# Attention numerators on one core: one accumulated sum per head in TensorE's bank, in place of two halves added by VectorE

## The chip, the cores and the metric

The kernel runs on one NeuronCore of a Trainium2 chip. The metric is the device time of one execution in microseconds (us), as the median of several runs. The time before is 2403.99 us (3 runs, 2402.54 to 2404.85).

## What is computed

The reference is one transformer block on 8 sequences of 2048 rows of 512, in float32:

```python
t_omega = einsum('bhnd,dm->bhnm', t, omega)            # q and k, 16 heads of 32, 128 features
q_prime = exp(t_omega - 0.5 * sum(t * t))              # the same for k_prime
denominator = einsum('bhnm,bhm->bhn', q_prime, k_prime.sum(2))
k_v = einsum('bhnm,bhnd->bhmd', k_prime, v)
numerator = einsum('bhnm,bhmd->bhnd', q_prime, k_v)
out = (numerator / (denominator + 1e-06)) @ Wout + bout
x = layernorm(x + out)
x = layernorm(x + x @ weight.T + pooled(x) @ disha)
```

A numerator and its denominator come from one product here: `k_v` has a 33rd column, the sum of the key features, so that 128 features times 33 columns give 32 numerators and one denominator for each head and row.

## The kernel before

**Tiles and chunks.** The 16384 rows are worked in 32 chunks of 512 rows, 4 chunks (c) to a sequence (b). Keys and values of a chunk are turned into features and summed into `k_v` over the 4 chunks of a sequence; the queries of the same sequence are worked one sequence later, so that in most of the program one chunk of keys and one chunk of queries are worked side by side. A chunk of queries has the number j (0 to 31).

**High and low halves.** TensorE multiplies 16-bit numbers here. Each operand is split into a high half and a low half (the difference), and a product is made of three: high by high, high by low, low by high. `kv_both` holds for each head 33 high columns and beside them 33 low ones, in bfloat16; `q_feat_hi` and `q_feat_lo` are the two halves of the query features.

**Order.** Five instruction streams (PE, ACT, DVE, POOL, SP) are unrolled and each follows an order of steps written out by hand (ORDER for most chunks, ORDER_LAST, ORDER_Q and ORDER_END at the end, and so on). In `QP2 FF3'. NM1 FF3' VP1. AT0 NM2` a step with a quote belongs to the chunk before, and a step with a point is the first half of twelve matmuls. ACT takes the steps in PE's order, DVE in the same order moved back by a few places (DVE_LAGS), or by an estimate of readiness at the end. Each engine waits for counting semaphores only.

**The step NM (lines 579 to 617, 713 to 718, 871 to 894).** A chunk of queries has 8 units NM0 to NM7: unit i is row tile i//2 and heads 0 to 7 or 8 to 15. For each of 8 heads TensorE multiplies the high features by the high and low columns at once (66 columns, line 609) and the low features by the high columns (33, line 614), which it adds onto the first 33. A bank has room for 15 pieces of 33 columns, so the eighth head (WIDE is 7) sums its three products in one place (lines 609, 612 and 614). ScalarE then copies the seven low pieces out of the bank into `nm_l` (line 717, semaphore nm_low), and VectorE adds bank and copy into `nm_f` (line 881, nm_sum). After nm_sum the bank is free, and TensorE's next unit, which writes the same bank, may start. VectorE then adds a small number to the 8 denominators (line 884), takes the reciprocal (887), and multiplies the numerators into `attn` (891, semaphore normed). TensorE transposes `attn` in the steps AT, which wait for normed.

**The last four chunks of queries** (j from 28, where `alone(b, c)` holds) have no keys beside them. There the three products of each head are summed in one place for all eight heads (lines 609, 612, 614 with 33 columns each), the units alternate between two banks, nothing is copied or added, and VectorE divides from the bank.

**The batch's end.** KFIN0 and KFIN1 (lines 845 to 870) are VectorE's steps that finish `k_v` after each sequence. POOL adds a bias to rows of x behind NM0, NM2, QF12 and NM4 (line 976).

Of the kernel before, what the change touches and what calls it, by code (L numbers as in the profile page):

```python
# [22 lines left out]
F32 = mybir.dt.float32  # L23
F16 = mybir.dt.float16
BF16 = mybir.dt.bfloat16
ALU = mybir.AluOpType
# [3 lines left out]
H, M = 16, 128  # L30
# [10 lines left out]
WV = W1 + DH  # L41
WN = W1 + W1
WIDE = 7
# [114 lines left out]
def build(nc, xt, x, wqkv, bqk, bv, wout, bout, omega, wffn, disha, out):  # L158
    ctx = ExitStack()
    with ctx:  # L160
        def sb(name, shape, dt):
            return ctx.enter_context(nc.sbuf_tensor(name, shape, dt))
# [23 lines left out]
        v_both = sb("v_both", [P, TPC, H, WV], F16)  # L186
        kv_both = sb("kv_both", [P, H, WN], BF16)
        kv_hi, kv_lo = kv_both[:, :, 0:W1], kv_both[:, :, W1:WN]

        q_feat = sb("q_feat", [P, H, HALF], F32)  # L190
        q_feat_lo = sb("q_feat_lo", [P, H, HALF], BF16)
        den = sb("den", [P, 2, 8], F32)
        nm_f, nm_l = (sb(f"nm_{s}", [P, 8, W1], F32) for s in "fl")
        attn = sb("attn", [P, D], F32)
# [63 lines left out]
        def units(bank):  # L258

            return bank[:, 0:(WIDE + 8) * W1].rearrange("p (u w) -> p u w", w=W1)  # L260

        LAST_Q = CPB * (B - 1)
        names = """wk_hi wk_lo wv_hi wv_lo wq_hi wq_lo wo_hi wo_lo wf_hi wf_lo xk_hi xk_lo pool_const dve_const setup kp_done vp_done kn_done kf_done kv_done
            k_hi k_sq k_lo v_hi_done v_lo_done kn_hi kn_lo k_exp kfl kfin fin_a fin_b fin_l fin_c nm_low nm_sum k_stacked
            qp_done qn_done qf_done nm_done at_done wo_done yt_done ff_done q_hi q_sq q_lo qn_hi qn_lo
# [40 lines left out]
        def alone(b, c):  # L306

            return CPB * b + c >= CPB * B
# [124 lines left out]
        def _(pe):  # L433
# [57 lines left out]
            def step(b, c, kind, i, what):  # L491
# [91 lines left out]
                elif kind == "NM":  # L583
# [5 lines left out]
                    if bank is bank_kf:  # L589
                        wait(pe, "k_exp", 16 * B * CPB)  # L590
                    if alone(b, c):
                        wait(pe, "nm_sum", 8 * LAST_Q)
                        wait(pe, "yt_lo_done", TPC * LAST_Q)
                        wait(pe, "normed", 8 * j + max(i - 1, 0))
                    else:
                        wait(pe, "nm_sum", 8 * j + i)
                        if i == 0 and j > 0:
                            wait(pe, "yt_lo_done", TPC * j - 1)
                        if i == 4:
                            wait(pe, "yt_lo_done", TPC * j + 1)  # L600
                        if j == LAST_Q - 1 and i == 6:
                            wait(pe, "at_lo_done", TPC * j + 3)
                    for hl in range(8):
                        h = 8 * u + hl
                        hh = G * (h % HPG) + h // HPG
                        pos = slice(P * (t % 2), P * (t % 2 + 1))
                        at = W1 * hl if alone(b, c) else WN * hl
                        width = WN if hl < WIDE and not alone(b, c) else W1
                        nc.tensor.matmul(bank[:, at:at + width], q_feat_hi[:, hh, pos], kv_both[:, h, 0:width],  # L609
                                         start=True, stop=False, skip_group_check=True)  # L610
                        if width == W1:
                            nc.tensor.matmul(bank[:, at:at + W1], q_feat_hi[:, hh, pos], kv_lo[:, h, :],
                                             start=False, stop=False, skip_group_check=True)
                        last = nc.tensor.matmul(bank[:, at:at + W1], q_feat_lo[:, hh, pos], kv_hi[:, h, :],  # L614
                                                start=False, stop=True, skip_group_check=True)
                    last.then_inc(S["nm_done"], 1)
# [30 lines left out]
        def _(act):  # L647
# [24 lines left out]
            def step(b, c, kind, i, what):  # L672
# [36 lines left out]
                elif kind == "Z":  # L709
                    wait(act, "rstd2", TPC * j + i + 1)  # L710
                    nc.scalar.activation(rows[:, i, :], bank_of(b, c, "FF", i)[:, :], ACT.Identity, bias=shift[:, i % 2:i % 2 + 1],
                                         scale=rstd[:, i % 2:i % 2 + 1]).then_inc(S["z_done"], 1)
                elif kind == "NM" and not alone(b, c):
                    m = 8 * j + i + 1
                    wait(act, "nm_done", m)
                    wait(act, "nm_sum", m - 1)
                    nc.scalar.activation(nm_l[:, 0:WIDE, :], units(bank_nm_of(b, c, i))[:, 1::2, :],
                                         ACT.Copy).then_inc(S["nm_low"], 1)
                elif kind == "AT":
                    wait(act, "at_done", TPC * j + i + 1)  # L720
                    wait(act, "wo_done", TPC * j + i - 1)
                    nc.scalar.activation(at_hi[:, i % 2, :, :], bank_of(b, c, kind, i)[:, :].rearrange("p (k n) -> p k n", k=KB),  # L722
                                         ACT.Copy).then_inc(S["at_hi_done"], 1)
                elif kind == "YT":
                    wait(act, "yt_done", TPC * j + i + 1)
                    wait(act, "ff_done", TPC * j + i - 1)
                    nc.scalar.activation(yt_hi[:, i % 2, :, :], bank_of(b, c, kind, i)[:, :].rearrange("p (k n) -> p k n", k=KB),
                                         ACT.Copy).then_inc(S["yt_hi_done"], 1)
# [5 lines left out]
        def _(dve):  # L734
# [3 lines left out]
            v.memset(minus_half[:, :], -0.5).then_inc(S["dve_const"], 1)  # L738
            v.memset(nm_l[:, WIDE, :], 0.0).then_inc(S["dve_const"], 1)
            v.memset(v_both[:, :, :, DH:W1], 1.0).then_inc(S["dve_const"], 1)  # L740
            v.memset(omega_s[96:98, :], WS).then_inc(S["dve_const"], 1)
            dve.wait_ge(S["dve_const"], 5)
            for j in range(HPG):
# [24 lines left out]
            v.memset(ones[:, :], 1.0 / D).then_inc(S["dve_const"], 1)  # L768
            dve.wait_ge(S["dve_const"], 12)
            v.tensor_tensor(omega_s[64:96, :], omega_f[64:96, :], omega_s[64:96, :],  # L770
# [43 lines left out]
            def step(b, c, kind, i, what):  # L814
# [56 lines left out]
                elif kind == "NM":  # L871
# [3 lines left out]
                    wait(dve, "normed", m - 1)  # L875
                    if alone(b, c):
                        sums = units(bank_nm_of(b, c, i))[:, 0:8, :]
                    else:
                        sums = nm_f
                        wait(dve, "nm_low", m)  # L880
                        v.tensor_tensor(nm_f[:, :, :], units(bank_nm_of(b, c, i))[:, 0::2, :], nm_l[:, :, :],  # L881
                                        ALU.add).then_inc(S["nm_sum"], 1)
                        wait(dve, "nm_sum", m)
                    v.tensor_scalar(den[:, 0, :], sums[:, :, DH:W1].rearrange("p h o -> p (h o)"), DEN_EPS,
# [79 lines left out]
        def _(pool):  # L964
# [4 lines left out]
                                    ).then_inc(S["pool_const"], 1)  # L969
            pool.wait_ge(S["dve_const"], 5)  # L970

# [57 lines left out]
```

## Time and profile before

| what | value |
|---|---|
| median of 3 runs | 2403.99 us |
| the profiled execution's own time | 2400.88 us |
| its span in the trace | 2399.1 us |
| mean granted clock of TensorE | 0.998 of full speed |
| TensorE busy (PE) | 2346.4 us |
| VectorE busy (DVE) | 1970.5 us |
| ScalarE busy (ACT) | 1268.3 us |
| GpSimd busy (POOL) | 281.7 us |

The profiled execution is 3.1 us shorter than the median of the runs; its span is 1.8 us shorter than its own time. Matmuls are pipelined: a matmul's own duration (0.18 us for 33 columns) is its way through the array, and what it costs the stream is the distance from its start to the start of the next one.

### The profile page before, as it was taken

Reading aid. Unit: us, or ns where it says so; the run is one execution under the profiler, and the core shown is the slowest. Engines: PE = TensorE matmul, PEld = TensorE weight load, DVE = VectorE, ACT = ScalarE, POOL = GpSimd, SP = SyncE. Lnnn points to the kernel's source line nnn. Section 1 sums busy time; section 2 is a strip of 40 time slices with the busy share of each in tenths; the row PEclk is TensorE's granted clock in tenths of the full one; section 3 lists DMA queues with packets and bytes.
Section 4 is the critical chain, followed back from the end, with each engine's and each line's share of the span. In section 5 each row is a group of like instructions: output and inputs, shape, how many; then the busy total and the mean of one; then the engine's idle time right before and its main releaser. Section 6 shows DMA issues by size and latency. Waiting matters only on the chain.

```text
span 2399.1 us, 55277 instructions
## 1 busy us (share of the span) xinstructions
PE 2346.4 (98%) x21224; PEld 1327.3 (55%) x21224; DVE 1970.5 (82%) x4007; ACT 1268.3 (53%) x2281; POOL 281.7 (12%) x390
## 2 busy tenths in 40 slices
PE   8999999999999999999999999999999999999998
PEld 4545555555555555555555555555555555555554
DVE  6778887888888888887888878888878888778776
ACT  4555555555555555555555555555555555555443
POOL 0001111001111011111011110111110111101221
PEclk9999999999999999999999999999999999999999
DMA  6332332333323323323323233233233232332231
GB/s 209 89 81 64 108 83 79 94 85 90 103 71 95 94 69 106 96 66 99 90 81 108 72 90 95 75 100 98 65 105 90 73 108 74 88 77 59 72 103 49
DMA packets 160277, 213.11 MB, mean 89 GB/s; under 512 B 19376, under 2 KB 119824, under 8 KB 156048
## 3 DMA queue, kind: packets, MB, share of 16 engines
q1 hardware_dynamic: 159440, 208.53, 31.4%
q8 instruction: 170, 2.79, 0.5%
q10 hardware_dynamic: 576, 1.05, 0.1%
q14 instruction: 91, 0.75, 0.1%
HBM read 73.19 MB, written 33.55 MB: 44 GB/s over the span
## 4 chain that ended last, share of the span: by engine, by line
PE 80%; DVE 13%; issue 4%; ACT 2%; SPq 0%; DMA 0%; DVEq 0%; POOL 0%; POOLq 0%; ACTq 0%
PE bank_y L459 23%; PE bank_a L459 21%; PE bank_x L459 11%; PE bank_kf L524 4%; PE bank_qf L578 4%; PE kv_ps L550 3%; DVE q_feat_lo L843 3%; PE bank_nm L609 3%; PE bank_x L626 2%; DVE k_feat_lo L836 2%; PE bank_nm L626 1%; DVE stats L788 1%; PE kv_ps L556 1%; PE bank_nm L614 1%; PE bank_x L486 1%
## 5 line engine op out<-in xcount | busy, mean ns | idle before, releaser
L706 ACT ACTIVATE q_feat<-bank_qf 128x512 f32<-128x512 f32 x512 | 305.7, 597 | 183.0 <-PE bank_qf L578 182.7
L696 ACT ACTIVATE k_feat<-bank_kf 128x512 f32<-128x512 f32 x512 | 306.0, 598 | 171.1 <-PE bank_kf L524 140.1
L836 DVE TENSOR_TENSOR k_feat_lo<-k_feat 128x512 bf16<-128x512 f32 x512 | 365.1, 718 | 14.4 <-ACT k_feat L696 14.0
L843 DVE TENSOR_TENSOR q_feat_lo<-q_feat 128x512 bf16<-128x512 f32 x512 | 351.0, 693 | 15.8 <-ACT q_feat L706 13.2
L987 POOL TENSOR_TENSOR rstd<-mean_var,minus_half 128x1 f32<-128x1 f32 x128 | 70.7, 552 | 1658.9 <-DVE mean_var L919 1658.9
L976 POOL TENSOR_TENSOR rows<-rows,bias_out 128x512 f32<-128x512 f32 x128 | 165.7, 1305 | 441.6 <-DMA rows<-x 441.6
L524 PE MATMUL bank_kf<-omega_s,stack_k 98*128 98x128 f16 x1920 | 185.8, 219 | 3.1 <-ACT k_feat L696 2.7
L550 PE MATMUL kv_ps<-v_both,k_feat 128*128 128x65 f16 (+1 forms) x2048 | 181.6, 190 | 6.7 <-DVE k_feat_lo L836 5.8
L578 PE MATMUL bank_qf<-stack_q,omega_s 98*128 98x256 f16 x960 | 183.7, 272 | 1.2 <-ACT q_feat L706 1.2
L556 PE MATMUL kv_ps<-v_both,k_feat_lo 128*128 128x33 f16 x2048 | 182.8, 179 | 0.0
L524 PEld LDWEIGHTS bank_kf<-omega_s,stack_k 98*128 98x128 f16 x1920 | 136.1, 97 | 77.6 <-issue 23.5
L550 PEld LDWEIGHTS kv_ps<-v_both,k_feat 128*128 128x128 bf16 x2048 | 153.3, 97 | 44.8 <-DVE k_feat_lo L836 9.2
L799 DVE SCALAR_TENSOR_TENSOR t_lo_k<-bank_a,bias_qk,t_hi_k 128x512 f16<-128x512 f32 x119 | 89.3, 751 | 97.3 <-ACT squares_k L669 97.3
L556 PEld LDWEIGHTS kv_ps<-v_both,k_feat_lo 128*128 128x128 bf16 x2048 | 142.6, 96 | 30.8
L459 PE MATMUL bank_y<-wout_lo,at_hi 128*128 128x512 f16 x512 | 152.2, 379 | 0.0
L459 PE MATMUL bank_x<-xt_hi,wqkv_lo 128*128 128x512 f16 x512 | 151.8, 378 | 0.0
L609 PE MATMUL bank_nm<-kv_both,q_feat 128*128 128x66 bf16 (+1 forms) x1920 | 138.8, 188 | 12.2 <-DVE nm_f L881 5.9
L609 PEld LDWEIGHTS bank_nm<-kv_both,q_feat 128*128 128x128 bf16 x1920 | 126.7, 97 | 35.1 <-issue 14.6
L799 DVE SCALAR_TENSOR_TENSOR t_lo_q<-bank_x,bias_qk,t_hi_q 128x512 f16<-128x512 f32 x128 | 95.8, 748 | 60.9 <-ACT squares_q L669 60.7
L664 ACT ACTIVATE t_hi_q<-bank_x,bias_qk 128x512 f16<-128x512 f32 x128 | 88.1, 688 | 106.6 <-PE bank_x L459 103.8
L614 PE MATMUL bank_nm<-kv_both,q_feat_lo 128*128 128x33 bf16 x1920 | 143.1, 178 | 0.0
L722 ACT ACTIVATE at_hi<-bank_x 128x512 f16<-128x512 f32 x83 | 49.6, 597 | 173.9 <-PE bank_x L626 173.9
(206 smaller groups left out, 5189.6 us busy)
## 6 DMA issues: line engine op xcount, KB each, us to landing
rows<-x SPq DMA_DIRECT2D x128, 256.0 KB, 2.9
out<-rows SPq DMA_DIRECT2D x128, 256.0 KB, 2.1
xt_f<-xt SPq DMA_DIRECT2D x31, 1024.0 KB, 5.0
stack_k<-t_hi_k SPq DMA_DIRECT2D x240, 128.0 KB, 2.4
stack_q<-t_hi_q SPq DMA_DIRECT2D x240, 128.0 KB, 2.4
stack_k<-t_lo_k SPq DMA_DIRECT2D x120, 128.0 KB, 2.4
stack_q<-t_lo_q SPq DMA_DIRECT2D x120, 128.0 KB, 2.4
stack_q<-t_hi_k SPq DMA_DIRECT2D x16, 128.0 KB, 2.5
```

Of the source, the lines that this page charges most:

```text
L459: last = nc.tensor.matmul(bank[:, :], lhs, rhs, start=n == 0, stop=n == 11)
L524: last = nc.tensor.matmul(bank_kf[:, M * jj:M * (jj + 1)], stack_of("k", kA)[0:STACK, g, jj, P * t:P * (t + 1)], omega_s[0:STACK, :], star ...
L550: nc.tensor.matmul(o[:, at:at + width], hi, v_both[:, t, h, 0:width], start=c == 0 and t == 0 and h % 8 == 0, stop=False, skip_group_check ...
L556: last = nc.tensor.matmul(o[:, at:at + W1], lo, v_both[:, t, h, 0:W1], start=False, stop=end, skip_group_check=True)
L578: last = nc.tensor.matmul(bank_qf[:, HALF * e:HALF * (e + 1)], omega_s[0:STACK, :], stack_of("q", j)[0:STACK, hh % G, hh // G, HALF * half ...
L609: nc.tensor.matmul(bank[:, at:at + width], q_feat_hi[:, hh, pos], kv_both[:, h, 0:width], start=True, stop=False, skip_group_check=True)
L614: last = nc.tensor.matmul(bank[:, at:at + W1], q_feat_lo[:, hh, pos], kv_hi[:, h, :], start=False, stop=True, skip_group_check=True)
L696: nc.scalar.activation(k_feat[:, i % 2, :], bank_kf[:, :], ACT.Exp, scale=1.0 / WS).then_inc(S["k_exp"], 1)
L706: nc.scalar.activation(q_feat[:, 2 * pair:2 * pair + 2, :], bank_qf[:, :].rearrange("p (e n) -> p e n", e=2), ACT.Exp, scale=1.0 / WS).the ...
L799: v.scalar_tensor_tensor(out=t_lo[s][:, i, :], in0=bank[:, :], scalar=bias_qk16[:, m:m + 1], in1=t_hi[s][:, i, :], op0=ALU.add, op1=ALU.su ...
L836: v.tensor_tensor(k_feat_lo[:, u, :], k_feat[:, u, :], k_feat_hi[:, u, :], ALU.subtract).then_inc(S["kfl"], 1)
L843: v.tensor_tensor(q_feat_lo[:, at, :], q_feat[:, at, :], q_feat_hi[:, at, :], ALU.subtract).then_inc(S["qfl"], 1)
```

## The change

Chunks before the last four now do what the last four did, except that all their units stay in one bank. Each head's three products of 33 columns are accumulated in one place, and 8 pieces of 33 columns lie in the bank. ScalarE's copy of the low pieces, VectorE's addition, the tiles `nm_f` and `nm_l` and the semaphores nm_low and nm_sum are gone. VectorE reads denominators and numerators from the bank. TensorE's next unit waits for normed where it waited for nm_sum. The operands `kv_hi` and `kv_lo` are two tiles instead of two parts of one.

```diff
-        kv_both = sb("kv_both", [P, H, WN], BF16)
-        kv_hi, kv_lo = kv_both[:, :, 0:W1], kv_both[:, :, W1:WN]
...
-        nm_f, nm_l = (sb(f"nm_{s}", [P, 8, W1], F32) for s in "fl")
+        kv_hi, kv_lo = (sb(f"kv_{s}", [P, H, W1], BF16) for s in ("hi", "lo"))
...
-            return bank[:, 0:(WIDE + 8) * W1].rearrange("p (u w) -> p u w", w=W1)
+            return bank[:, 0:8 * W1].rearrange("p (u w) -> p u w", w=W1)
...
-                    if alone(b, c):
-                        wait(pe, "nm_sum", 8 * LAST_Q)
+                    wait(pe, "normed", 8 * j + (max(i - 1, 0) if alone(b, c) else i))
+                    if i == 0 and j == LAST_Q:
                         wait(pe, "yt_lo_done", TPC * LAST_Q)
-                        wait(pe, "normed", 8 * j + max(i - 1, 0))
-                    else:
-                        wait(pe, "nm_sum", 8 * j + i)
-                        if i == 0 and j > 0:
-                            wait(pe, "yt_lo_done", TPC * j - 1)
...
-                        at = W1 * hl if alone(b, c) else WN * hl
-                        width = WN if hl < WIDE and not alone(b, c) else W1
-                        nc.tensor.matmul(bank[:, at:at + width], q_feat_hi[:, hh, pos], kv_both[:, h, 0:width],
-                                         start=True, stop=False, skip_group_check=True)
-                        if width == W1:
-                            nc.tensor.matmul(bank[:, at:at + W1], q_feat_hi[:, hh, pos], kv_lo[:, h, :],
-                                             start=False, stop=False, skip_group_check=True)
-                        last = nc.tensor.matmul(bank[:, at:at + W1], q_feat_lo[:, hh, pos], kv_hi[:, h, :],
-                                                start=False, stop=True, skip_group_check=True)
+                        at = W1 * hl
+                        for n, (q, kv) in enumerate(((q_feat_hi, kv_hi), (q_feat_hi, kv_lo), (q_feat_lo, kv_hi))):
+                            last = nc.tensor.matmul(bank[:, at:at + W1], q[:, hh, pos], kv[:, h, :],
+                                                    start=n == 0, stop=n == 2, skip_group_check=True)
...
-                elif kind == "NM" and not alone(b, c):
-                    m = 8 * j + i + 1
-                    wait(act, "nm_done", m)
-                    wait(act, "nm_sum", m - 1)
-                    nc.scalar.activation(nm_l[:, 0:WIDE, :], units(bank_nm_of(b, c, i))[:, 1::2, :],
-                                         ACT.Copy).then_inc(S["nm_low"], 1)
...
-                    if alone(b, c):
-                        sums = units(bank_nm_of(b, c, i))[:, 0:8, :]
-                    else:
-                        sums = nm_f
-                        wait(dve, "nm_low", m)
-                        v.tensor_tensor(nm_f[:, :, :], units(bank_nm_of(b, c, i))[:, 0::2, :], nm_l[:, :, :],
-                                        ALU.add).then_inc(S["nm_sum"], 1)
-                        wait(dve, "nm_sum", m)
+                    sums = units(bank_nm_of(b, c, i))
```

The other lines of the diff follow from these: one constant fewer in VectorE's set-up and the counts that wait for it, and the same waits for yt_lo_done and at_lo_done written in another form.

The steps keep their places in every order. What moves is within them. TensorE's end of unit NM2 and start of unit NM3 in an early chunk of queries, before:

```order
L609 MATMUL bank_nm<-kv_both,q_feat 128x66
L614 MATMUL bank_nm<-kv_both,q_feat_lo 128x33
L609 MATMUL bank_nm<-kv_both,q_feat 128x33
L612 MATMUL bank_nm<-kv_both,q_feat 128x33
L614 MATMUL bank_nm<-kv_both,q_feat_lo 128x33
L524 MATMUL bank_kf<-omega_s,stack_k 128x128 [waits k_exp,k_stacked]
L524 MATMUL bank_kf<-omega_s,stack_k 128x128 x3
L459 MATMUL bank_a<-wqkv_lo,xt_hi 128x512 x2
L459 MATMUL bank_a<-wqkv_hi,xt_lo 128x512 [waits xt_lo_done]
L459 MATMUL bank_a<-wqkv_hi,xt_lo 128x512 x3
L578 MATMUL bank_qf<-stack_q,omega_s 128x256 [waits q_exp]
L609 MATMUL bank_nm<-kv_both,q_feat 128x66 [waits nm_sum,qfl]
```

The same place with the change (line numbers are the changed kernel's):

```order
L603 MATMUL bank_nm<-kv_hi,q_feat 128x33
L603 MATMUL bank_nm<-kv_lo,q_feat 128x33
L603 MATMUL bank_nm<-kv_hi,q_feat_lo 128x33
L521 MATMUL bank_kf<-omega_s,stack_k 128x128 [waits k_exp,k_stacked]
L521 MATMUL bank_kf<-omega_s,stack_k 128x128 x3
L456 MATMUL bank_a<-wqkv_lo,xt_hi 128x512 x2
L456 MATMUL bank_a<-wqkv_hi,xt_lo 128x512 [waits xt_lo_done]
L456 MATMUL bank_a<-wqkv_hi,xt_lo 128x512 x3
L575 MATMUL bank_qf<-stack_q,omega_s 128x256 [waits q_exp]
L603 MATMUL bank_nm<-kv_hi,q_feat 128x33 [waits normed,qfl]
```

The work between the two units is the same; a unit is 24 matmuls of 33 columns where it was 7 of 66 and 10 of 33, and its first one waits for normed. VectorE at the same unit, NM2, before (`at_lo` is the low half of the transposed quotients, the step AT0):

```order
L897 TENSOR_TENSOR at_lo<-bank_x,at_hi 128x512 [waits at_hi_done]
L881 TENSOR_TENSOR nm_f<-bank_nm,nm_l 128x264 [waits nm_low,normed,nm_done]
L884 TENSOR_SCALAR den<-nm_f 128x8 [waits nm_sum]
L887 RECIPROCAL den<-den 128x8 [waits den_done]
L891 TENSOR_TENSOR attn<-nm_f,den 128x256 [waits at_done,rec_done]
```

With the change:

```order
L872 TENSOR_TENSOR at_lo<-bank_x,at_hi 128x512 [waits at_hi_done]
L859 TENSOR_SCALAR den<-bank_nm 128x8 [waits normed,nm_done]
L862 RECIPROCAL den<-den 128x8 [waits den_done]
L866 TENSOR_TENSOR attn<-bank_nm,den 128x256 [waits at_done,rec_done]
```

The addition is gone from between `at_lo` and the denominators, and both readers name the bank.

## Rows read from the trace of the kernel before

**Rows 1.** Page, parts 1 and 2: TensorE's busy time, and busy tenths by slice
```profile
PE 2346.4 (98%) x21224; PEld 1327.3 (55%) x21224; DVE 1970.5 (82%) x4007; ACT 1268.3 (53%) x2281; POOL 281.7 (12%) x390
PE   8999999999999999999999999999999999999998
```
**Rows 2.** Page, part 4: the chain that ended last, by engine
```profile
PE 80%; DVE 13%; issue 4%; ACT 2%; SPq 0%; DMA 0%; DVEq 0%; POOL 0%; POOLq 0%; ACTq 0%
```
**Rows 3.** Busy time by stretch: PE, PEld, DVE, ACT, POOL, then granted clock, DMA
```profile
219.00:2190.00 1971.00, 1960.48 (x17698) 1114.77 (x17697) 1648.12 (x3344) 1070.63 (x1942) 236.20 (x324) 1.00 0.32 88
```
**Rows 4.** Line 881: ns min/median/max, who waited for it (us, times)
```profile
L881 DVE TENSOR_TENSOR nm_f<-bank_nm,nm_l x224: 417/426/434, 179.9 to 2197.6; 128x264 f32<-128x264 f32 x112
...
  PE bank_nm L609: 5.9, 7
```
**Rows 5.** Timeline (start, us, engine): a unit of 17 matmuls and what follows it
```profile
1201.55 0.19 PE L609 MATMUL bank_nm<-kv_both,q_feat 128*128 128x66 bf16 x1
...
1202.02 0.38 PE L459 MATMUL bank_x<-xt_hi,wqkv_lo 128*128 128x512 f16 x1
```
**Rows 6.** Timeline: a unit of 24 matmuls in the last four chunks, j = 28
```profile
2219.30 0.18 PE L609 MATMUL bank_kf<-kv_both,q_feat 128*128 128x33 bf16 x1
...
2219.91 0.59 PE L459 MATMUL kv_ps<-wffn_hi,yt_hi 128*128 128x512 f16 x2
```
**Rows 7.** Groups by line and form: busy us, mean ns, idle before
```profile
L717 ACT ACTIVATE nm_l<-bank_nm 128x231 f32<-128x231 f32 x224 | 81.6, 364 | 102.3 <-PE bank_nm L614 101.4
...
L609 PEld LDWEIGHTS bank_nm<-kv_both,q_feat 128*128 128x128 bf16 x1920 | 126.7, 97 | 35.1 <-issue 14.6 <-DVE q_feat_lo L843 7.3
```
**Rows 8.** Lines 884 and 891 by operands: ns min/median/max
```profile
L884 DVE TENSOR_SCALAR den<-bank_nm x16: 154/156/167, 2219.7 to 2379.7; 128x8 f32<-128x8 f32 x16
L891 DVE TENSOR_TENSOR attn<-nm_f,den x224: 424/424/1202, 180.8 to 2198.5; 128x256 f32<-128x256 f32 x112
L891 DVE TENSOR_TENSOR attn<-bank_nm,den x16: 424/425/426, 2220.3 to 2380.2; 128x256 f32<-128x256 f32 x16
```
**Rows 9.** Timeline from NM2's last matmul to NM3's first, mid-program
```profile
1208.54 0.18 PE L614 MATMUL bank_nm<-kv_both,q_feat_lo 128*128 128x33 bf16 x1
...
1208.93 0.69 DVE L897 TENSOR_TENSOR at_lo<-bank_x,at_hi 128x512 f16<-128x512 f32 x1 [0.71 <-ACT at_hi L722]
...
1209.17 1.28 POOL L976 TENSOR_TENSOR rows<-rows,bias_out 128x512 f32<-128x512 f32 x1
...
1209.54 0.42 DVE L881 TENSOR_TENSOR nm_f<-bank_nm,nm_l 128x264 f32<-128x264 f32 x1
...
1209.99 0.48 DVE L884 TENSOR_SCALAR den<-nm_f 128x8 f32<-128x8 f32 x1
...
1210.30 0.19 PE L609 MATMUL bank_nm<-kv_both,q_feat 128*128 128x66 bf16 x1
```
**Rows 10.** Timeline at a sequence's end: VectorE's part of NM0, TensorE's NM1
```profile
473.34 0.42 DVE L881 TENSOR_TENSOR nm_f<-bank_nm,nm_l 128x264 f32<-128x264 f32 x1
473.79 0.17 DVE L884 TENSOR_SCALAR den<-nm_f 128x8 f32<-128x8 f32 x1
473.90 0.19 PE L609 MATMUL bank_nm<-kv_both,q_feat 128*128 128x66 bf16 x1 [0.85 <-DVE nm_f L881]
...
474.00 0.20 DVE L887 RECIPROCAL den<-den 128x8 f32<-128x8 f32 x1
...
474.24 0.42 DVE L891 TENSOR_TENSOR attn<-nm_f,den 128x256 f32<-128x256 f32 x1
```
**Rows 11.** Timeline: the addition of NM4 and NM5's first matmul; of NM6 and NM7's
```profile
1230.59 0.42 DVE L881 TENSOR_TENSOR nm_f<-bank_nm,nm_l 128x264 f32<-128x264 f32 x1
...
1232.00 0.19 PE L609 MATMUL bank_nm<-kv_both,q_feat 128*128 128x66 bf16 x1
...
1244.02 0.43 DVE L881 TENSOR_TENSOR nm_f<-bank_nm,nm_l 128x264 f32<-128x264 f32 x1 [0.57 <-ACT nm_l L717]
...
1244.86 0.20 PE L609 MATMUL bank_nm<-kv_both,q_feat 128*128 128x66 bf16 x1
```

More of the change, by code:

```diff
@@ L41 @@
 WV = W1 + DH
-WN = W1 + W1
 WIDE = 7
@@ L258, in units @@
         def units(bank):
-            return bank[:, 0:(WIDE + 8) * W1].rearrange("p (u w) -> p u w", w=W1)
+            return bank[:, 0:8 * W1].rearrange("p (u w) -> p u w", w=W1)
         LAST_Q = CPB * (B - 1)
         names = """wk_hi wk_lo wv_hi wv_lo wq_hi wq_lo wo_hi wo_lo wf_hi wf_lo xk_hi xk_lo pool_const dve_const setup kp_done vp_done kn_done kf_done kv_done
-            k_hi k_sq k_lo v_hi_done v_lo_done kn_hi kn_lo k_exp kfl kfin fin_a fin_b fin_l fin_c nm_low nm_sum k_stacked
+            k_hi k_sq k_lo v_hi_done v_lo_done kn_hi kn_lo k_exp kfl kfin fin_a fin_b fin_l fin_c k_stacked
             qp_done qn_done qf_done nm_done at_done wo_done yt_done ff_done q_hi q_sq q_lo qn_hi qn_lo
@@ L590, in step @@
                         wait(pe, "k_exp", 16 * B * CPB)
-                    if alone(b, c):
-                        wait(pe, "nm_sum", 8 * LAST_Q)
+                    wait(pe, "normed", 8 * j + (max(i - 1, 0) if alone(b, c) else i))
+                    if i == 0 and j == LAST_Q:
                         wait(pe, "yt_lo_done", TPC * LAST_Q)
-                        wait(pe, "normed", 8 * j + max(i - 1, 0))
-                    else:
-                        wait(pe, "nm_sum", 8 * j + i)
-                        if i == 0 and j > 0:
-                            wait(pe, "yt_lo_done", TPC * j - 1)
[L599 to L602, printed above, removed]
+                    elif i == 0 and 0 < j < LAST_Q:
+                        wait(pe, "yt_lo_done", TPC * j - 1)
+                    if i == 4 and j < LAST_Q:
+                        wait(pe, "yt_lo_done", TPC * j + 1)
+                    if i == 6 and j == LAST_Q - 1:
+                        wait(pe, "at_lo_done", TPC * j + 3)
                     for hl in range(8):
@@ L738, in _ @@
             v.memset(minus_half[:, :], -0.5).then_inc(S["dve_const"], 1)
-            v.memset(nm_l[:, WIDE, :], 0.0).then_inc(S["dve_const"], 1)
             v.memset(v_both[:, :, :, DH:W1], 1.0).then_inc(S["dve_const"], 1)
             v.memset(omega_s[96:98, :], WS).then_inc(S["dve_const"], 1)
-            dve.wait_ge(S["dve_const"], 5)
+            dve.wait_ge(S["dve_const"], 4)
             for j in range(HPG):
@@ L768, in _ @@
             v.memset(ones[:, :], 1.0 / D).then_inc(S["dve_const"], 1)
-            dve.wait_ge(S["dve_const"], 12)
+            dve.wait_ge(S["dve_const"], 11)
             v.tensor_tensor(omega_s[64:96, :], omega_f[64:96, :], omega_s[64:96, :],
@@ L969, in _ @@
                                     ).then_inc(S["pool_const"], 1)
-            pool.wait_ge(S["dve_const"], 5)
+            pool.wait_ge(S["dve_const"], 4)
             def add_bias(j, t):
```

## The prediction, made before the changed kernel was timed

> **What bounds the kernel now.** I read the page's busy line first. TensorE is busy 98% of the span, and the row of slices under it shows 9 in all but the first and the last; VectorE follows with 82% [rows 1]. The chain that ended last says the same from another side: 80% of it is TensorE's work, 13% VectorE's, 2% ScalarE's [rows 2]. Busy time of pipelined matmuls can hide short gaps, so I then took the stretch from 219 to 2190 us, where keys and queries are worked side by side: TensorE is busy 1960.5 of 1971.0 us at full clock, so at most 10.5 us of seen idle time can be won there [rows 3]. Last I asked what the removed wait costs. Of 224 additions, TensorE waited for 7, 5.9 us in all [rows 4]. TensorE's stream is thus the path. What counts is what the change adds to this stream, then any wait longer than before; time taken off VectorE and ScalarE counts only where TensorE waited for them.
>
> **TensorE's units.** A unit before goes from its first matmul at 1201.55 to the next step's at 1202.02, 0.47 us for 17 matmuls [rows 5]. The form that the change puts everywhere runs already in the last four chunks: there 24 matmuls take from 2219.30 to 2219.91, 0.61 us, or 25.4 ns each [rows 6]. The columns are the same in both, 7 x 66 + 10 x 33 = 24 x 33 = 792, so the time goes into the seven more starts, 20 ns each net. The change adds 0.61 - 0.47 = 0.14 us to 8 units in 28 chunks, 224 in all: **+31.4 us**, all on the path. This is not an operation that has to be bounded, since the form and its duration stand in this trace; what could differ is only that other work surrounds it.
>
> **ScalarE's copy and VectorE's addition.** The copies are 81.6 us of ScalarE (0.364 each) [rows 7], the additions 224 x 0.426 = 95.4 us of VectorE [rows 4]. Both lie beside TensorE's work, and I count nothing for them except the give-back below. In their place the denominators and numerators are read from the bank. In the last chunks the division costs 0.425 from the bank where it costs 0.424 from `nm_f`, and the small addition to the denominators takes 0.154 to 0.167 [rows 8] against the 0.17 of an undisturbed one on `nm_f` [rows 10]. So: nothing. Here the Trainium skill has a rule against the change (VectorE: DVE Perf Modes, Rules for kernel authors): elementwise work on a matmul's output either takes the slow mode or, if many operations follow, is copied to SBUF first. By it the three readers would be the dearer ones and the copy would be worth keeping, yet only VectorE would pay, and the sum would stay as it is; the two equal durations of the division say that the reader pays nothing here.
>
> **The longer hold of the bank.** The next unit now waits for the quotients. The chain of three operations lasts from 473.79 to 474.24 + 0.42 = 474.66, 0.87 us, where the addition took 0.42; TensorE's matmul started 0.14 after the addition's end (473.76 to 473.90) [rows 10]. I take that 0.87 from the moment at which the addition began, if VectorE had earlier work until then, and compare with the start of the next unit, which is 0.14 later than before by the longer unit ahead of it. What waits behind TensorE's stalled matmul is all of TensorE, so each stall counts in full.
> - NM2 to NM3: the addition begins at 1209.54, as the low half `at_lo` ahead of it ends. The chain would end at 1210.41 and NM3 start at 1210.55, against 1210.30 + 0.14 = 1210.44 [rows 9]. **+0.11 in each of 28 chunks, +3.1 us.** This step is late now: a wait that isn't there before.
> - NM0 to NM1 at a sequence's end, where VectorE is late with k_v: the chain ends at 473.34 + 0.87 = 474.21, NM1 starts at 474.35 for 473.90, +0.45, of which 0.14 is in the first term [rows 10]. Times the 7 waits of rows 4: **+2.2 us.**
> - NM4 to NM5: ready at 1230.59 + 0.87 + 0.14 = 1231.60, wanted at 1232.14. NM6 to NM7: ready at 1245.03 if it began as late as the addition did, wanted at 1245.00; but VectorE had stood idle 0.57 us for the copy, which no longer comes between, so it is ready some 0.4 earlier [rows 11]. Nothing for both. Without those slacks of half a microsecond each would cost its excess 28 times.
>
> **What is given back.** The 10.5 us of rows 3 hold the 5.9 of rows 4, which stay. Of the other 4.6, waits for VectorE's and ScalarE's other results, I take half, **-2.3 us**; the ends are nothing and all 10.5.
>
> **Sum.** 31.4 + 3.1 + 2.2 - 2.3 = +34.4 us. The span of 2399.1 becomes 2433.5 and the profiled execution's own 2400.9 becomes 2435.3. The median of the runs stands 3.1 above that execution; with the same distance it becomes **2438.4 us**, 1.4% more. Some 0.2%, 4.8 us, is what a measurement of this kernel can tell from no change.
>
> **Rivals.**
> 1. *VectorE's relief fills TensorE's gaps and no new wait comes.* For it: VectorE is the busiest engine next to TensorE and loses 5% of its work. Against: in rows 3 hardly a gap is left to fill. 31.4 - 10.5 = +20.9, 2424.9 us.
> 2. *The division is held up as well.* The denominators' small addition at NM2 took 0.48 for 0.17, while GpSimd's addition ran (1209.17 to 1210.45) [rows 9]. Against: read from the bank it never took over 0.167 in the last chunks, which have the same GpSimd work. If the reciprocal or the division caught the same 0.31 at NM3's wait, 28 times, that is 8.7 more; with no give-back 34.4 + 2.3 + 8.7 = +45.4, 2449.4 us.
> 3. *The other side: VectorE sets the pace, and the removed addition counts.* Its place is each unit's chain from the last matmul by copy and addition to the quotients. For it: 13% of the chain is VectorE's. If every addition lay on the path, 34.4 - 95.4 = -61.0, 2343 us. It decides for faster once over 34.4 of the 95.4 us, a third of the additions, are on the path; that TensorE waited for 7 of 224 speaks against it.
> 4. *Matmuls are paid by column.* Both forms have 792, so the unit's term is nothing and 3.1 + 2.2 - 2.3 stays, with 0.25 for 0.11 and 0.45 for 0.31, since the units are no later: 7.0 + 3.2 - 2.3 = +7.9, 2412 us; without the waits no change. Rows 5 and 6 speak against it, unless 24 short matmuls are slower there only for the bank switched at their side.
> 5. *The stream pays for weight loads.* One takes 0.097 us [rows 7]; seven more, not overlapped, are 0.68 us a unit and +152 us, 2556. Against: 24 pairs ran in 0.61 us, a quarter of 24 x 0.097. The Trainium skill (TensorE: Matmul & The Clock Gate, Back-to-back issue gap) says that in a stream of such pairs both operations set the spacing, some 81 ns a matmul at 128 columns; taken as the price of each of the seven, an estimate from that page, it would be 0.57 us a unit and +127 us. The trace doesn't agree: 25.4 ns with a weight load before each.
>
> **How the numbers follow.** The forecast has 0.75, rival 1 0.09, rival 2 0.10, rival 3 0.02, rival 4 0.03, rival 5 0.01. The range of 2425 to 2450 takes in the forecast and rivals 1 and 2, with the ends of the give-back and of the new waits. Faster by over 0.2% is rival 3 and half a hundredth of rival 4, 0.02; within 0.2% is the rest of what rival 4 can give without waits, 0.02; slower has 0.96.
>
> **What would show it.** In the profile after, TensorE should have 1568 more matmuls (7 x 224) and a span near 2433; a unit in mid-program should take 0.61 us; NM3's first matmul should wait about 0.1 us for the division, and at a sequence's end NM1 for about 0.3 longer than before; the denominators should take 0.16 each even beside GpSimd's work; VectorE's busy time should fall by about 100 us and ScalarE's by 82, with no gain. A unit of 0.5 us, or waits at NM5 and NM7, would show the sum wrong; a span below 2399 would show the first paragraph wrong.

## The result and the profile after

The changed kernel takes 2432.64 us in the median (4 runs, 2431.86 to 2432.85) where the kernel before takes 2403.26 (4 runs). The recorded ratio is 1.0131, with a 95% interval of 1.0119 to 1.0142 (the quotient of these two medians is 1.0122, that of the two spans 1.0132): slower, 5.8 us under the forecast of 2438.4 and inside its range. The profiled execution has a span of 2430.7 us, 31.6 more than before.

Page of the changed kernel, part 1 (busy us, share, instructions) and part 4 (the chain that ended last):

```profile
PE 2376.4 (98%) x22792; PEld 1357.2 (56%) x22792; DVE 1872.8 (77%) x3782; ACT 1199.5 (49%) x2057; POOL 315.0 (13%) x390
...
PE 80%; DVE 10%; issue 4%; ACT 3%; POOL 2%; SPq 0%; DMA 0%; DVEq 0%; POOLq 0%; ACTq 0%
```

TensorE has 22792 - 21224 = 1568 matmuls more, VectorE 97.7 us less work and ScalarE 68.8 [rows 1] (the copies were 81.6, but records that lie back to back overlap, and busy time counts an overlap once). Two things stand here that were not forecast: GpSimd, whose instructions are the same, is busy 33.3 us longer, and it has 2% of the chain, where it had none [rows 2].

The unit, and the two late starts that were forecast. Timeline of the changed kernel from NM2's first matmul to NM3's first, mid-program:

```profile
1224.49 0.18 PE L603 MATMUL bank_nm<-kv_hi,q_feat 128*128 128x33 bf16 x1
...
1225.07 0.18 PE L603 MATMUL bank_nm<-kv_hi,q_feat_lo 128*128 128x33 bf16 x1
1225.10 0.38 PE L521 MATMUL bank_kf<-omega_s,stack_k 98*128 98x128 f16 x4
1225.13 1.27 POOL L951 TENSOR_TENSOR rows<-rows,bias_out 128x512 f32<-128x512 f32 x1
...
1225.93 0.16 DVE L859 TENSOR_SCALAR den<-bank_nm 128x8 f32<-128x8 f32 x1
...
1226.36 0.42 DVE L866 TENSOR_TENSOR attn<-bank_nm,den 128x256 f32<-128x256 f32 x1
...
1226.61 0.38 PE L575 MATMUL bank_qf<-stack_q,omega_s 98*128 98x256 f16 x2
...
1226.93 0.18 PE L603 MATMUL bank_nm<-kv_hi,q_feat 128*128 128x33 bf16 x1
```

The unit lasts from 1224.49 to 1225.10, 0.61 us [against rows 5]. The denominators take 0.16 although GpSimd adds beside them, where they took 0.48 [rows 9]. The quotients end at 1226.36 + 0.42 = 1226.78, and NM3 starts 0.15 later. Two matmuls of QF8 lie 0.11 apart, so NM3 could have started at 1226.61 + 0.22 = 1226.83: it is 0.10 late.

The same at a sequence's end, where NM1 waits:

```profile
477.26 0.16 DVE L859 TENSOR_SCALAR den<-bank_nm 128x8 f32<-128x8 f32 x1
...
477.69 0.42 DVE L866 TENSOR_TENSOR attn<-bank_nm,den 128x256 f32<-128x256 f32 x1
...
478.26 0.18 PE L603 MATMUL bank_nm<-kv_hi,q_feat 128*128 128x33 bf16 x1 [0.87 <-DVE attn L866]
```

0.87 us of seen idle time for 0.85 [rows 10]: hardly longer. VectorE's chain began earlier: the conversion of k_v ahead of it took 0.98 us for 1.25 beside GpSimd's addition, which alone makes up 0.27 of the 0.31 us forecast. One place doesn't show the rest. The next table has all seven, in us: how late NM1's first matmul starts (its distance from the start before it, less 0.22), and by how much the conversion and the low half of k_v ahead of it took longer than the 0.30 and 0.43 that they take alone. Where one of them took longer in the places looked at, GpSimd's addition ran beside it: before, at 1933.58, the low half took 1.45, and GpSimd added from 1933.47 to 1934.74.

```
NM1 starts at, before     180    474    767    1059   1351   1643   1936   sum
late, before              1.35   1.01   1.07   1.07   1.00   0.06   1.07   6.6
k_v longer, before        0      0.95   1.01   1.02   0.95   0      1.02   4.9
late, after               1.64   1.03   1.45   0.57   0.34   0.57   0.35   5.9
k_v longer, after         0      0.68   1.10   0.22   0      0.22   0      2.2
```

After the first place, the lateness is the hold-up of k_v and 0.06 before, the hold-up and 0.35 after; in the first place, which has no hold-up, it grew from 1.35 to 1.64. So the forecast step is there, 0.29 us for 0.31, seven times. It is hidden because GpSimd's addition fell less on the k_v steps in this execution, 2.2 us for 4.9. That this goes with the change is not shown: the same changed kernel, profiled again as e0_after, has other hold-ups at the same places (0.42 us for 0.68 at the second, 0.42 for none at the last).

What had not been forecast is seen where TensorE now waits longest, by the waits of the changed kernel (us in total, times, longest):

```profile
PE bank_x L615 <- DVE half_norm L792: 7.3, 27, 0.3
...
PE bank_nm L603 <- DVE attn L866: 6.3, 9, 1.5
```

In 27 chunks the transposes of AT2 wait for VectorE's `half_norm`, a step that the change doesn't touch. What happened ahead of it, in the changed kernel's timeline:

```profile
1251.46 0.17 DVE L859 TENSOR_SCALAR den<-bank_nm 128x8 f32<-128x8 f32 x1
...
1251.89 0.42 DVE L866 TENSOR_TENSOR attn<-bank_nm,den 128x256 f32<-128x256 f32 x1
1252.23 1.28 DVE L818 TENSOR_TENSOR k_feat_lo<-k_feat 128x512 bf16<-128x512 f32 x2
1252.26 1.30 POOL L965 TENSOR_SCALAR shift<-mean_var,rstd 128x1 f32<-128x1 f32 x1
...
1253.60 0.78 ACT L700 ACTIVATE rows<-bank_y,shift,rstd 128x512 f32<-128x512 f32 x1 [1.39 <-POOL shift L965]
...
1254.52 1.02 PE L456 MATMUL bank_y<-wffn_hi,yt_hi 128*128 128x512 f16 x4
...
1255.57 0.75 DVE L781 SCALAR_TENSOR_TENSOR t_lo_k<-bank_a,bias_qk,t_hi_k 128x512 f16<-128x512 f32 x1 [2.05 <-ACT squares_k L658]
...
1256.95 0.69 DVE L792 SCALAR_TENSOR_TENSOR half_norm<-bank_x,half_norm 128x512 f16<-128x512 f32 x1
...
1257.79 0.63 PE L615 MATMUL bank_x<-ident,attn 128*128 128x128 f32 x4 [0.27 <-DVE half_norm L792]
```

And the same place in the kernel before (part of its trace that no group above shows):

```profile
1235.40 0.43 DVE L881 TENSOR_TENSOR nm_f<-bank_nm,nm_l 128x264 f32<-128x264 f32 x1
...
1236.18 0.27 POOL L990 TENSOR_SCALAR shift<-mean_var,rstd 128x1 f32<-128x1 f32 x1
...
1236.48 0.78 ACT L711 ACTIVATE rows<-bank_y,shift,rstd 128x512 f32<-128x512 f32 x1 [1.10 <-POOL shift L990]
1236.65 1.29 DVE L836 TENSOR_TENSOR k_feat_lo<-k_feat 128x512 bf16<-128x512 f32 x2
```

After unit NM5, VectorE makes two feature differences `k_feat_lo` in a row. Before, the addition and the division stood until 1236.65, by when GpSimd had its small product `shift` (0.27 us) done. Without the addition the differences start at 1252.23, 0.03 ahead of `shift`, and `shift` takes 1.30 us: it ends when they do. ScalarE's Z0 (its scaling of the rows at 1253.60) needs it and has the projections' copies queued behind it; VectorE waits 2.05 us for these before `t_lo_k`, and `half_norm` follows; and TensorE waits twice: for Z0 ahead of FF1 (the feed-forward product of the next row tile, into `bank_y`), and for `half_norm` ahead of AT2. The Trainium skill (GPSIMD Engine Reference, Specifications) says that GpSimd shares its SBUF interfaces with VectorE and is in contention with instructions that read two SBUF inputs, as `k_feat_lo` does; by that rule, the trace agrees, with 1.30 for 0.27.

How much TensorE loses at each place doesn't come out of busy time. A matmul's record lasts 0.18 us or more from its start through the array, so a gap of up to some 0.2 us between two starts is covered by it. The table is worked out from the starts of all matmuls in 24 chunks of queries (the third to the twenty-sixth). The period is the time from one chunk to the next; KV are the products that sum k_v. A gap is the distance from one start to the next, less the usual distance of that form (0.216 us at 512 columns, 0.109 in QF and the transposes, 0.055 in KF, 0.026 to 0.030 in the short ones), summed where more than 0.03 is left. All in us a chunk; the last column is what the matmuls alone take, the period less all gaps (0.22 ahead of the norms and of the transposes into bank_nm are the same in every kernel).

```
kernel     period   gap before NM   KV      AT in bank_x   FF in bank_y   matmuls alone
before     73.105   0.418           0.313   0.207          -              71.95
after      74.239   0.272           -       0.435          0.263          73.05
```

So the period grew by 1.134 us, times 28 chunks 31.8, which is the whole difference of the spans. It is three things: 1.10 for the matmuls, the waits of before (0.94) gone but for NM's 0.27, and 0.70 of waits behind the slow `shift`. Unit by unit, NM's gap is 0.22 at NM1 and 0.20 at NM4 before, and 0.18 at NM1 and 0.09 at NM3 after. The experiments take these apart.

### The profile page after: what moved, and what is told of

It reads as the page before. It is cut to its first block, busy times and chain, and to the rows that moved or that the text cites. A ratio compares the mean times of both kernels' runs of the same rounds, so it can differ in the third digit from the quotient of the medians.

```text
span 2430.7 us, 57709 instructions
## 1 busy us (share of the span) xinstructions
PE 2376.4 (98%) x22792; PEld 1357.2 (56%) x22792; DVE 1872.8 (77%) x3782; ACT 1199.5 (49%) x2057; POOL 315.0 (13%) x390
## 4 chain that ended last, share of the span: by engine, by line
PE 80%; DVE 10%; issue 4%; ACT 3%; POOL 2%; SPq 0%; DMA 0%; DVEq 0%; POOLq 0%; ACTq 0%
PE bank_a L456 22%; PE bank_y L456 21%; PE bank_x L456 13%; PE bank_nm L603 5%; PE bank_qf L575 5%; PE bank_kf L521 4%; PE kv_ps L547 2%; PE bank_x L615 2%; PE bank_nm L615 2%; DVE xt_lo L931 2%; POOL shift L965 1%; PE kv_ps L553 1%; PE bank_a L483 1%; DVE stats L770 1%; ACT squares_k L658 1%
## 5 line engine op out<-in xcount | busy, mean ns | idle before, releaser
L825 DVE TENSOR_TENSOR q_feat_lo<-q_feat 128x512 bf16<-128x512 f32 x512 | 357.1, 705 | 25.5 <-ACT q_feat L695 22.4
L951 POOL TENSOR_TENSOR rows<-rows,bias_out 128x512 f32<-128x512 f32 x128 | 170.7, 1344 | 454.9 <-DMA rows<-x 454.9
L603 PE MATMUL bank_nm<-kv_hi,q_feat 128*128 128x33 bf16 x1920 | 169.8, 178 | 9.6 <-DVE attn L866 6.3
L603 PEld LDWEIGHTS bank_nm<-kv_hi,q_feat 128*128 128x128 bf16 x1920 | 153.8, 97 | 35.5 <-issue 19.3
L603 PE MATMUL bank_nm<-kv_hi,q_feat_lo 128*128 128x33 bf16 x1920 | 169.5, 177 | 0.0
L603 PE MATMUL bank_nm<-kv_lo,q_feat 128*128 128x33 bf16 x1920 | 169.3, 177 | 0.0
L553 PEld LDWEIGHTS kv_ps<-v_both,k_feat_lo 128*128 128x128 bf16 x2048 | 142.5, 96 | 30.8
L603 PEld LDWEIGHTS bank_nm<-kv_lo,q_feat 128*128 128x128 bf16 x1920 | 150.2, 97 | 12.6
```

What stands on the lines that cost most here:

```text
L553: last = nc.tensor.matmul(o[:, at:at + W1], lo, v_both[:, t, h, 0:W1], start=False, stop=end, skip_group_check=True)
L603: last = nc.tensor.matmul(bank[:, at:at + W1], q[:, hh, pos], kv[:, h, :], start=n == 0, stop=n == 2, skip_group_check=True)
L825: v.tensor_tensor(q_feat_lo[:, at, :], q_feat[:, at, :], q_feat_hi[:, at, :], ALU.subtract).then_inc(S["qfl"], 1)
L951: nc.gpsimd.tensor_tensor(rows[:, t, :], rows[:, t, :], bias_out[:, :], ALU.add).then_inc(S["xb_done"], 1)
```

## Experiments

Ratios are to the kernel before, timed beside each on the same chip; periods and gaps are read as in the table.

### The count of matmuls alone

e1_count: before, with each wide product issued as two.

```diff
-                        nc.tensor.matmul(bank[:, at:at + width], q_feat_hi[:, hh, pos], kv_both[:, h, 0:width],
+                        nc.tensor.matmul(bank[:, at:at + W1], q_feat_hi[:, hh, pos], kv_hi[:, h, :],
                                          start=True, stop=False, skip_group_check=True)
-                        if width == W1:
+                        if width == WN:
+                            nc.tensor.matmul(bank[:, at + W1:at + WN], q_feat_hi[:, hh, pos], kv_lo[:, h, :],
+                                             start=True, stop=False, skip_group_check=True)
+                        else:
```

> The kernel before with each product of 66 columns issued as two of 33 columns into the same two places; copy, addition and waits as before. It changes nothing of what is computed. Theory (the seven more starts per unit are the price): a unit in mid-program takes 0.61 us for 0.47, the profiled span grows by 28 to 31 us to 2427 to 2430, ratio to before 1.012 to 1.013; GpSimd's small operation for the shift of FF0 stays at 0.27 us, since VectorE keeps its addition. Rival (columns are paid, 792 in both; the change lost its time by the hold of the bank and by reading from it): span within 2 us of 2399, ratio 1.000.

Measured: 2413.42 us, ratio 1.0054 (1.0039 to 1.0069), span 2410.7. Less than half of the 28 to 31 us of the theory, and clearly more than the rival's nothing. In one point its expectation is not right, that nothing of what is computed changes: the second start stands between two products of one sum. The Trainium skill (PSUM — Partial Sum Buffer, The four PSUM rules) says that a starting matmul clears the marks of the whole bank, not only of its own columns, and that the other sum's next product then overwrites it. By that rule e1_count leaves the high by high product out of seven sums of eight; no trace shows the marks themselves. e1b_count has the low product last, with nothing between the two that are summed.

e1b_count:

```diff
                         last = nc.tensor.matmul(bank[:, at:at + W1], q_feat_lo[:, hh, pos], kv_hi[:, h, :],
                                                 start=False, stop=True, skip_group_check=True)
+                        if width == WN:
+                            last = nc.tensor.matmul(bank[:, at + W1:at + WN], q_feat_hi[:, hh, pos], kv_lo[:, h, :],
+                                                    start=True, stop=True, skip_group_check=True)
```

> As the experiment e1, with the product with the low columns issued last of the three, so that nothing stands between the two products that are summed in one place. If e1's time was that of the seven starts less the waits that they cover: the same as e1, ratio 1.004 to 1.007, a unit of 0.61 us, a steady chunk of 73.5 us. If e1's order or its sums had a part in its time: another ratio.

Measured: 2415.23 us beside 2401.37, ratio 1.0055 (1.0042 to 1.0067), span 2410.3. A unit in its timeline:

```profile
1209.42 0.18 PE L609 MATMUL bank_nm<-kv_both,q_feat 128*128 128x33 bf16 x1
1209.45 0.18 PE L614 MATMUL bank_nm<-kv_both,q_feat_lo 128*128 128x33 bf16 x1
1209.47 0.18 PE L617 MATMUL bank_nm<-kv_both,q_feat 128*128 128x33 bf16 x1
...
1210.03 0.59 PE L459 MATMUL bank_x<-xt_hi,wqkv_lo 128*128 128x512 f16 x2
```

0.61 us, as forecast, and the matmuls alone take 73.04 us a chunk, 1.09 more (8 x 0.137). But the period is 73.482, 0.38 more: the gaps fell from 0.94 to 0.22 (NM 0.083, KV 0.021, AT 0.118). VectorE does the same work as before (1970.0 us busy) in longer chunks, and so is late less often. Two thirds of the added matmul time, 0.72 x 28 = 20 us, stand where TensorE had waited anyway. Of the 0.72, though, 0.19 is NM1's at the sequences' ends, most of it because k_v was held up less by GpSimd (1.1 us in the seven places for 4.9); that this comes from the longer units is not shown.

### The collision

e0_after is the changed kernel again, as the measure for the next three.

> The changed kernel once more, beside the next three on one chip: ratio 1.012 to 1.014 to before, span near 2431.

Measured: 2433.06 us beside 2400.66, ratio 1.0138 (1.0124 to 1.0152), period 74.236.

e4_wait_shift:

```diff
                 elif kind == "KF":
+                    if i == 6 and order_at(b, c) == 1:
+                        wait(dve, "rstd2", TPC * j + 1)
                     wait(dve, "k_exp", 16 * kA + i + 1)
```

> The changed kernel with one wait more: VectorE's sixth key feature difference (KF6) waits for GpSimd's shift of FF0. Theory (the two feature differences, which the dropped addition let start earlier, hold GpSimd's shift at 1.30 us for 0.27, by which ScalarE's Z0 and with it TensorE's FF1 start 0.26 late and the transposes of AT2 0.44 for 0.21): the shift takes 0.27 us again, both stalls go back, 0.26 + 0.23 = 0.49 us in 27 chunks, 13 us less than the changed kernel, ratio to before 1.007. Rival A (TensorE has other waits behind these, which take their place): less than 4 us, ratio 1.012. Rival B (VectorE's added wait makes it late): slower than the changed kernel.

Measured: 2412.61 us, ratio 1.0053 (1.0041 to 1.0066), 20.4 us less than e0_after, against 13 expected. The line of `shift` in this kernel (ns min/median/max; who waited for it, us, times):

```profile
L967 POOL TENSOR_SCALAR shift<-mean_var,rstd x128: 267/267/1126, 212.0 to 2406.2; 128x1 f32<-128x1 f32 x128
...
  DVE k_feat_lo L820: 6.8, 28
```

VectorE waits 28 times, 0.24 us each, and GpSimd's busy time is back at 285.9 us. The gaps before AT and FF are both gone, 0.435 + 0.263 = 0.70 a chunk, times 28 the 20 us. The expectation was short because it left AT's old 0.21 standing, which was gone too. The chain that ended last is now 91% TensorE:

```profile
PE 91%; DVE 4%; ACT 2%; issue 2%; SPq 0%; DMA 0%; DVEq 0%; POOL 0%; POOLq 0%; ACTq 0%
```

e5_dead_add gives VectorE a useless addition in place of the wait:

```diff
                     sums = units(bank_nm_of(b, c, i))
+                    if i == 5 and order_at(b, c) == 1:
+                        v.tensor_tensor(nm_f[:, :, :], sums, nm_l[:, :, :], ALU.add).then_inc(S["nm_dead"], 1)
+                        wait(dve, "nm_dead", j + 1)
```

> The changed kernel with a dead addition ahead of the division at unit NM5 alone, in the same shape as the dropped one (bank plus a tile of zeros, its result unused). Theory of the collision: more work on VectorE makes it faster, since the feature differences start 0.46 us later: the shift overlaps them less, its 1.30 us falls to 0.27, 13 us less than the changed kernel. If the collision is without effect on the time: within 3 us of the changed kernel. If VectorE's work at this place counts: up to 27 x 0.46 = 12 us slower.

Measured: 2411.76 us, ratio 1.0049 (1.0036 to 1.0061): 28 additions more and 21 us less. `shift` is short again, by the groups of GpSimd (busy us, mean ns; it was 74.7, 583 in the changed kernel):

```profile
L970 POOL TENSOR_SCALAR shift<-mean_var,rstd 128x1 f32<-128x1 f32 x128 | 46.3, 362 | 12.6
```

A wait and a dead instruction have only the later start of the two differences in common, and both give the same time. That shows the collision as the cause of 20 us.

### The longer hold of the bank

e2_hold: before, where units wait for the quotients.

```diff
-                        wait(pe, "nm_sum", 8 * j + i)
+                        wait(pe, "normed", 8 * j + i)
```

> The kernel before with one edit: TensorE's next unit waits for normed where it waited for nm_sum; matmuls, copy and addition as before. Theory (a unit's start counts in full once it is late): NM3 is late by 1209.99 + 0.48 + 0.04 + 0.20 + 0.04 + 0.42 + 0.14 - 1210.30, about 1.0 us, 28 times, NM7 by 1245.36 + 0.14 - 1244.86 = 0.6 us, 28 times, NM1 at the end of a sequence by 0.9 us, 7 times: +51 us, less what other waits give up, so 35 to 51 us, span 2434 to 2450, ratio 1.015 to 1.021. Rival (the order leaves room for the division, a late start is caught up by shorter waits behind it): under 5 us, ratio under 1.002.

Measured: 2438.29 us beside 2399.97, ratio 1.0157 (1.014 to 1.0174), 38 us more, as the theory has it. Its waits:

```profile
PE bank_nm L609 <- DVE attn L891: 52.8, 68, 2.8
```

The gap before NM is 2.175 us a chunk for 0.418, those before KV and AT fell to 0.012 and 0.072. By unit it is 1.0 us at NM3, 0.65 at NM7, the rest at NM1, and NM5 isn't late even here. With copy and addition in the way the hold would be dear; the change can afford it because it drops both.

e7_wait_swap: e4 with the division of NM2 ahead of AT0's low half on VectorE.

```diff
+at0, nm2 = (next(n for n, p in enumerate(DVE_ORDERS[1]) if p[:2] == x) for x in (("AT", 0), ("NM", 2)))
+DVE_ORDERS[1].insert(at0, DVE_ORDERS[1].pop(nm2))
```

> The changed kernel with the wait of the experiment e4 and, on VectorE, the division of NM2 ahead of the low half of AT0. Theory (NM3 is late by 0.09 us in each of 28 chunks, since the division of NM2 stands behind that low half): the gap before NM3 goes, 28 x 0.09 = 2.5 us less than e4. Rival (the low half, 0.8 us later, makes the second half of WO0 or the key features late): slower than e4.

Measured: 2410.24 us, ratio 1.0042 (1.0028 to 1.0056). The 2.4 us under e4 are the size expected, but the intervals overlap. The trace shows the step itself: the gap before NM went from 0.302 to 0.153 us a chunk, and the period by 0.149, from 73.548 to 73.399.

### What a matmul costs

e3_two: the changed kernel without the product of high features and low columns; that part of the sum is left out.

```diff
-                        for n, (q, kv) in enumerate(((q_feat_hi, kv_hi), (q_feat_hi, kv_lo), (q_feat_lo, kv_hi))):
+                        for n, (q, kv) in enumerate(((q_feat_hi, kv_hi), (q_feat_lo, kv_hi))):
```

> The changed kernel without the product of high features and low columns (16 matmuls a unit for 24 in all 256 units; this part of the sum is left out). Theory (a start of a short matmul costs 25.4 ns whatever its columns): a unit takes 0.41 us for 0.61, 256 x 0.203 = 52 us less than the changed kernel, 2381 of 2433 in the median, ratio to before 0.991, minus a few us where the waits for the division, now met 0.2 us earlier, grow by as much (NM3: up to 28 x 0.2 = 5.6 us, so 0.991 to 0.994). Rival (columns are paid, 0.42 ns each): 256 x 264 x 0.00042 = 28 us less, 2404, ratio 1.001.

Measured: 2395.85 us, ratio 0.9985 (0.9975 to 0.9994), between the two. The matmuls alone take 71.43 us a chunk, 1.62 less, 0.203 a unit and so 25.4 ns each, as the theory has it and not the columns. But the gaps grew: NM 0.567 for 0.272, FF 0.499 for 0.263, AT 0.435 as before; 0.53 of the 1.62 are lost again. A faster TensorE meets the slow `shift` earlier. The time alone would have misled here.

### The change in one unit of eight

If TensorE before was late behind VectorE by 0.94 us a chunk, the change should pay where its relief comes just ahead of these places. In the kernel before, NM4 alone gets the changed form; counts of semaphores are adapted. e9 takes NM4 and NM5 with e4's wait, e10 takes NM2 and NM4.

```diff
+        NARROW = (4,)
+        def is_wide(m):
+            return m < 8 * LAST_Q and m % 8 not in NARROW
...
-                        width = WN if hl < WIDE and not alone(b, c) else W1
+                        width = WN if hl < WIDE and is_wide(8 * j + i) else W1
```

> The kernel before with unit NM4 alone in the changed form (24 matmuls, no copy, no addition, NM5 waits for normed). Theory (TensorE before is late behind VectorE by some 0.9 us a chunk, at key features, NM4 and AT2, which a fuller VectorE queue causes): the relief of 0.46 us ahead of these places gives back more than the 0.14 us that the unit costs; 27 to 28 x (0.14 - 0.3 to 0.5) = 4 to 10 us less than before, ratio 0.996 to 0.998. Rival (TensorE is the bound and its waits are nothing): 28 x 0.14 = 4 us more, ratio 1.002.

> The kernel before with NM4 and NM5 in the changed form and VectorE's wait for GpSimd's shift of FF0 ahead of KF6. Theory: as e8, with 0.14 us more in the second unit and at most the rest of the waits given back: within 3 us of e8 on either side. Rival (all relief counts alike): a further 6 us less.

> The kernel before with NM2 and NM4 in the changed form. Theory (relief counts only just ahead of a place where TensorE is late; behind NM2 VectorE has idle time before those places): 28 x (0.14 + 0.1 for NM3's later start) = 7 us more than e8. Rival (all relief of VectorE adds up): 5 us or more less than e8.

Measured, beside 2401.37 us:

| kernel | median us | ratio (95%) | period | gaps before NM, KV, AT |
|---|---|---|---|---|
| e8_narrow4 | 2391.51 | 0.9955 (0.9943 to 0.9968) | 72.707 | 0.436, -, 0.015 |
| e9_narrow45 | 2393.18 | 0.9961 (0.9947 to 0.9974) | 72.727 | 0.336, -, - |
| e10_narrow24 | 2390.27 | 0.9953 (0.9941 to 0.9966) | 72.613 | 0.230, -, - |

All three beat both kernels, by 8 to 11 us against before. In e8 the gaps before KV and AT, 0.52 us together, are gone for 0.09 of matmul time. e9 is as expected: the second unit costs what it gives. e10 was expected 7 us above e8 and is 1.2 below, within the intervals; in its period the 0.13 us more of matmuls are paid by a smaller gap before NM. The gap before NM4 alone fell from 0.31 in e8 to 0.03. So relief behind NM2 does reach NM4, 20 us later, and the expectation that VectorE's idle time in between uses it up was not right. The waits of e8 show what is left:

```profile
PE bank_nm L620 <- DVE q_feat_lo L854: 6.9, 15, 2.3
...
PE bank_nm L620 <- DVE nm_f L892: 3.5, 5, 1.2
```

## Why the prediction came out as it did

The forecast of +34.4 us stands against +29.4 in the medians and +31.6 in the spans, with the right sign and inside the range. Its main terms were right in mechanism and size; of the small terms one was far too small, and a term as large as its error was missing. The two nearly cancel, and that the total came out so near is luck.

- **The units, +31.4.** Right: 0.61 us for 0.47, 8 x 0.137 x 28 = 30.8, confirmed alone by e1b.
- **NM2 to NM3, +3.1.** Right: late by 0.10 in the timeline for 0.11, and e7 removes it.
- **NM1 at a sequence's end, +2.2.** Right in mechanism and size, 0.29 us for 0.31 in the table of the seven places, but not seen in the sum: the waits fell by 0.7 us in all. The step held the start of VectorE's chain fixed, and the k_v steps ahead of it were held up 2.7 us less beside GpSimd's additions.
- **NM5 and NM7, nothing.** Right. e2 shows that NM7's slack was needed (0.65 us late there with the longer chain); NM5's was not, it was on time even in e2.
- **The reader pays nothing in the bank.** Right: 0.16 and 0.42 us. The Trainium skill's rule (VectorE: DVE Perf Modes, Rules for kernel authors), by which the copy would be kept, had no price here.
- **What is given back, -2.3.** This is the step that failed. It measured about -20 us. With the collision removed (e4), the waits before KV (0.31 us a chunk), NM4 (0.20) and AT (0.21) are all gone; in e1b, 0.72 us a chunk go behind TensorE's longer units alone, with what is said there of NM1. The bound of 10.5 us came from busy time, "at most 10.5 us of seen idle time can be won there", and was no bound, as the starts show 0.94 us of gaps a chunk, 26 us in 28 chunks, in the same stretch. The Trainium skill (Trainium Kernel Development and Optimization, Best Practices) warns of that share in a like question: the distance to the roofline is not to be judged by matmul's busy share. The trace agrees: it is 98% in both kernels.
- **Missing: what VectorE starts sooner, and what that collides with, +20 us.** The prediction said of the dropped addition that it would bring "no gain" and asked nothing of the instructions that move up. It saw the contention in rows 9, as rival 2, but only as something that GpSimd does to VectorE's division; it came the other way round, from VectorE's next steps to GpSimd's smallest one, with ScalarE and TensorE behind it. e4 and e5 remove it.
- **The rivals.** Rival 1 (relief fills the gaps) was half true, and its price was bounded too low. Rival 3 (VectorE's pace) has a true core that e8 shows. Rival 4 is excluded by e1b and e3 in the matmuls' own time. Of rival 5, no unit shows a weight load's 0.097.

What stays open: the 0.42 us before NM in the kernel before fell to 0.08 in e1b, and to only 0.30 in e4. Some 0.1 of e4's is NM3's start; the rest is NM1's, and goes with the hold-up of the k_v steps (4.9 us in seven places before, 1.1 in e1b, 3.0 in e4). When GpSimd's addition falls on them, and whether a kernel can keep it away, no run tries.

## What to carry to other kernels

Where the busiest engine is pipelined, measure its waits by the distances between starts, form by form, before saying that nothing can be given back; here that was 26 us where busy time showed 10.5. When an instruction is taken off an engine that is not the bound, look at what moves up into its place and which engine it may hold up there: an instruction whose time seems to cost nothing may be what keeps two engines apart. A trade of TensorE time for VectorE time is worth making unit by unit, where the second engine is late, and not everywhere: in all units it cost 1.3%, in one of eight it gained 0.45%.

## What the runs showed of the hardware

- GpSimd's product of one element a partition took 1.30 us for 0.27 when VectorE began an operation with two SBUF inputs 0.03 us ahead of it and a second behind that; it ended with the second. VectorE's two were not slowed (1.28 us for both, 1.29 before).
- VectorE's conversion of k_v (128x264) takes 0.30 us alone and took up to 1.25 before and 1.40 after where GpSimd's addition fell on it; its low half took 1.45 for 0.43.
- The denominators' addition took 0.48 us from SBUF beside GpSimd's addition [rows 9] and 0.16 from the bank beside the same.
- Short matmuls of 33 columns start 25.4 ns apart, those of 66 some 30, with a weight load ahead of each, whether they are summed in one place or written to two.
